# Three PSUM places of the decays, taken in turn over half tiles or over all tiles

### What is the reference?

```python
x = silu(causal_conv(x, conv_w, conv_b))          # 128 channels
delta = softplus(einsum(dt, dt_w) + dt_b)
A = -exp(A_log)                                   # 128 channels x 16 states
def step(h, inp):
    u_t, d_t, B_t, C_t = inp
    dA = exp(d_t[..., None] * A)                  # the decay
    h = dA * h + (d_t * u_t)[..., None] * B_t[:, None, :]
    y = einsum('bdn,bn->bd', h, C_t)
    return (h, y)
y = scan(step) + u * D
y = y * silu(z); return y @ out_w.T
```

### What was edited?

The places are counted on over the borders of the tiles: `place_of(turn, h, q)` is `(32 turn + 16h + q) % 3`, with turn the number of the tile modulo 3, which each engine's program passes down (the loop body holds 6 tiles). So every decay follows the one three pairs earlier in its place. Before, at the start of a tile, decay 0 followed pair 14, decay 1 pair 15 and decay 2 pair 13; now they follow pairs 13, 14 and 15, as they did and do at the border inside a tile. The waits and the zero columns follow from that.

```diff
--- before.py
+++ after.py
@@ -70,14 +70,15 @@
     return sum(1 for n in range(q) if n not in BY_POOL)
 
 
-def place_before(h, q):
-
-    order = [(g, n) for g in range(2) for n in range(PAIRS)]
-    at = order.index((h, q))
-    for back in range(1, len(order)):
-        g, n = order[at - back]
-        if PLACE[g][n] == PLACE[h][q]:
-            return g, n, (h - g) % 2 if back < PAIRS + q else 2
+def place_of(turn, h, q):
+
+    return (2 * PAIRS * turn + PAIRS * h + q) % DECAY_RING
+
+
+def place_before(q):
+
+    n = q - DECAY_RING
+    return n % PAIRS, int(n < 0)
 
 
 def pool_before(q):
@@ -108,7 +109,6 @@
 
 
 DECAY_RING = 3
-PLACE = [[(PAIRS * h + q) % DECAY_RING for q in range(PAIRS)] for h in range(2)]
 GATHER = (4, 8, 12)
 
 
@@ -232,16 +232,19 @@
 
         def over_tiles(engine, body, tail):
 
-            body(0, None, 0, 0)
+            def turn(i):
+                return i % DECAY_RING
+
+            body(0, None, 0, 0, turn(0))
             with engine.Fori(0, (TILES - 2) // ROUND) as k:
                 for n in range(ROUND):
-                    body(ROUND * k + 1 + n, 0, 0, 0)
-            body(TILES - 1, 0, 0, 1)
-            body(TILES, 0, 1, 1)
+                    body(ROUND * k + 1 + n, 0, 0, 0, turn(1 + n))
+            body(TILES - 1, 0, 0, 1, turn(TILES - 1))
+            body(TILES, 0, 1, 1, turn(TILES))
             with engine.Fori(0, (TILES - 2) // ROUND) as k:
                 for n in range(ROUND):
-                    body(ROUND * k + TILES + 1 + n, 1, 1, 1)
-            body(2 * TILES - 1, 1, 1, None)
+                    body(ROUND * k + TILES + 1 + n, 1, 1, 1, turn(TILES + 1 + n))
+            body(2 * TILES - 1, 1, 1, None, turn(2 * TILES - 1))
             tail(2 * TILES)
 
         def units(i, prev, cur, nxt):
@@ -339,7 +342,7 @@
             for m in range(ROW - 1):
                 load_c(0, m)
 
-            def body(i, prev, cur, nxt):
+            def body(i, prev, cur, nxt, turn):
                 for U, h, w_prev, w_next, w_next2 in units(i, prev, cur, nxt):
                     rows = numbered(i, h, nxt)
                     taken = {(s.kind, s.d): after for s, _, _, after in rows}
@@ -577,10 +580,10 @@
                     nc.scalar.activation(e_one[:, :], e_one[:, :], ACT.Identity, scale=-1.0,
                                          bias=1.0).then_inc(s_soft, 1)
 
-            def make_decay(U, h, s, q):
+            def make_decay(U, h, s, q, turn):
                 m, j = group_of(q)
-                place = decay[PLACE[h][q]]
-                _, n, back = place_before(h, q)
+                place = decay[place_of(turn, h, q)]
+                n, back = place_before(q)
                 if n in BY_POOL:
 
                     at_least(act, s_state, 2 * PAIRS * (U - back) + 2 * n + 2)
@@ -625,7 +628,7 @@
             for part in range(4):
                 softplus(1, part, 15)
             for q in range(AHEAD):
-                make_decay(0, 0, 0, q)
+                make_decay(0, 0, 0, q, 0)
 
             def take(s, use, before, U, h, w_prev, w_next, w_next2):
                 if s.kind == "z" and w_next2 is not None:
@@ -651,16 +654,16 @@
                     at_least(act, s_store, 16 * (U - 1))
                     take_out(w_prev == 1)
 
-            def body(i, prev, cur, nxt):
+            def body(i, prev, cur, nxt, turn):
                 for U, h, w_prev, w_next, w_next2 in units(i, prev, cur, nxt):
                     rows = numbered(i, h, nxt)
                     taken = {(s.kind, s.d): after for s, _, _, after in rows}
                     for q in range(PAIRS):
                         ahead = q + AHEAD
                         if ahead < PAIRS:
-                            make_decay(U, h, cur, ahead)
+                            make_decay(U, h, cur, ahead, turn)
                         elif w_next is not None:
-                            make_decay(U + 1, 1 - h, w_next, ahead - PAIRS)
+                            make_decay(U + 1, 1 - h, w_next, ahead - PAIRS, turn + h)
                         for s, use, before, _ in rows:
                             if s.act == q:
                                 take(s, use, before, U, h, w_prev, w_next, w_next2)
@@ -705,7 +708,7 @@
                 nc.vector.tensor_tensor(e_log[:, px(d)], p_bank[:, :], u[h][:, px(d)],
                                         ALU.mult).then_inc(s_evac, 1)
 
-            def scan(U, h, q, d):
+            def scan(U, h, q, d, turn):
                 if d == FWD:
                     dve.wait_ge(s_decay, PAIRS * U + q + 1)
                     dve.wait_ge(s_drive, PAIRS * U + q + 1)
@@ -716,7 +719,7 @@
                     at_least(dve, s_read_g, (NG + 1) * (U + last // NG) + last % NG + 1)
                     out = state[:, (NG * h + n) % STATE_RING, :]
                 else:
-                    out = decay[PLACE[h][q]][:, :]
+                    out = decay[place_of(turn, h, q)][:, :]
                 step = 1 if d == FWD else -1
                 to = out[:, px(d)]
                 if q == SHARED and d == REV:
@@ -724,11 +727,11 @@
                     at_least(dve, s_read_g, (NG + 1) * U)
                     to = state_half[:, :]
                 nc.vector.tensor_tensor_scan(to[:, ::step],
-                                             decay[PLACE[h][q]][:, px(d)][:, ::step],
+                                             decay[place_of(turn, h, q)][:, px(d)][:, ::step],
                                              drive[:, q % DRIVE_RING, px(d)][:, ::step], 0.0,
                                              ALU.mult, ALU.add).then_inc(s_state, 1)
 
-            def read_state(U, h, q):
+            def read_state(U, h, q, turn):
 
                 m, j = group_of(q)
                 dve.wait_ge(s_c[m], 16 * (U + 1))
@@ -736,7 +739,7 @@
                 at_least(dve, s_ysum, ROW * U + m - 1)
                 part = px(FWD) if q == SHARED else slice(0, WIDE)
                 dve.wait_ge(s_state, 2 * PAIRS * U + 2 * q + (1 if q == SHARED else 2))
-                nc.vector.tensor_tensor(read[:, q % READ_RING, part], decay[PLACE[h][q]][:, part],
+                nc.vector.tensor_tensor(read[:, q % READ_RING, part], decay[place_of(turn, h, q)][:, part],
                                         c_rep[:, m, part], ALU.mult).then_inc(s_read_v, 1)
 
             def gate(U, h, z_taken, projected):
@@ -756,15 +759,15 @@
                 rows = numbered(i, 0, nxt) if h == 1 else numbered(i - 1, 1, 0)
                 return [use for s, use, _, _ in rows if s.kind == kind][-1]
 
-            def body(i, prev, cur, nxt):
+            def body(i, prev, cur, nxt, turn):
                 for U, h, w_prev, w_next, w_next2 in units(i, prev, cur, nxt):
                     for q in range(PAIRS):
-                        scan(U, h, q, FWD)
+                        scan(U, h, q, FWD, turn)
                         if q > 0 and q - 1 not in BY_POOL:
-                            read_state(U, h, q - 1)
-                        scan(U, h, q, REV)
+                            read_state(U, h, q - 1, turn)
+                        scan(U, h, q, REV, turn)
                         if q == PAIRS - 1:
-                            read_state(U, h, q)
+                            read_state(U, h, q, turn)
                         if q == GATE and not (prev is None and h == 0):
 
                             z_taken = FIRST_TAKEN - 2 + TAKEN * (U - 1)
```

### What does the profiler show before the change?

How to read it: one execution, slowest core, us unless ns; L and a number is a source line. 1 busy time by engine, 2 the same in 40 slices (tenths; PEclk the granted TensorE clock), 3 DMA queues, 4 the chain that set the end, 5 groups by cost and what they waited for, 6 DMA issues and landing times. The chain is left out here.

```text
span 27985.0 us, 284715 instructions
## 1 busy us (share of the span) xinstructions
PE 18123.9 (65%) x62778; PEld 5245.1 (19%) x62778; DVE 25924.2 (93%) x24107; ACT 16971.9 (61%) x23653; POOL 25531.3 (91%) x11268
## 2 busy tenths in 40 slices
PE   6666666666666666666666666666666666666572
PEld 1111111111111111111111111111111111111120
DVE  8999999999999999999999999999999999999321
ACT  6666666666666666666666666666666666665232
POOL 8999999999999999999999999999999999999000
PEclk8888888888888888888888888888888888887786
DMA  5555555555555555555555555555555555555967
GB/s 188 200 199 200 199 199 199 197 198 199 199 200 199 200 197 200 199 197 197 198 199 199 200 199 199 198 200 197 196 199 199 200 199 199 198 199 182 186 131 179
DMA packets 1915003, 5473.38 MB, mean 196 GB/s; under 512 B 214002, under 2 KB 642818, under 8 KB 1901458
## 3 DMA queue, kind: packets, MB, share of 16 engines
q1 hardware_dynamic: 1912968, 5451.83, 57.5%
HBM read 4644.92 MB, written 805.60 MB: 195 GB/s over the span
## 5 line engine op out<-in xcount | busy, mean ns | idle before, releaser
L793 POOL TENSOR_TENSOR drive<-du_rep,b_rep 128x1024 f32<-128x1024 f32 x8192 | 19125.7, 2363 | 314.6 <-DVE state L726 186.1
L726 DVE TENSOR_TENSOR_SCAN decay<-decay,drive 128x512 f32<-128x512 f32 x10752 | 12618.1, 1211 | 127.9 <-POOL drive L793 65.0
L596 ACT ACTIVATE decay<-delta_rep,a_neg 128x1016 f32<-128x1016 f32 x8192 | 8994.7, 1106 | 594.0 <-DMA delta_rep<-delta_spread 465.9
L450 PE MATMUL y_bank<-read,sel_f 128*32 128x512 f32 x32768 | 5366.0, 786 | 2009.7 <-DVE gated L748 1800.0
L739 DVE TENSOR_TENSOR read<-decay,c_rep 128x1024 f32<-128x1024 f32 (+1 forms) x5632 | 6490.4, 1152 | 0.0
L726 DVE TENSOR_TENSOR_SCAN state<-decay,drive 128x512 f32<-128x512 f32 x5120 | 6164.5, 1204 | 0.4 <-ACT decay L596 0.2
L806 POOL TENSOR_TENSOR read<-state,c_rep 128x1024 f32<-128x1024 f32 x2560 | 6040.9, 2360 | 0.1
L592 ACT COPY decay<-zeros 128x8 f32<-128x8 f32 x5632 | 946.2, 168 | 6944.2 <-DVE read L739 6897.3
L427 PE MATMUL p_bank<-e_one,sel_f 128*128 128x512 f32 x2048 | 1607.6, 877 | 2801.9 <-ACT e_one L577 2610.8
L414 PE MATMUL p_bank<-u,to_dt 128*128 128x512 f32 x2048 | 1527.4, 836 | 1898.7 <-ACT vpos L540 1252.7
L404 PE MATMUL p_bank<-xt,taps 128*128 128x512 f32 x4096 | 2082.3, 630 | 1002.1 <-ACT u L535 521.0
(11 more groups left out here) (109 smaller groups left out, 14258.1 us busy)
## 6 DMA issues: line engine op xcount, KB each, us to landing
du_rep<-du_spread SPq DMA_DIRECT2D x2048, 512.0 KB, 6.2
delta_rep<-delta_spread SPq DMA_DIRECT2D x2048, 512.0 KB, 5.5
b_rep<-bc_spread SPq DMA_DIRECT2D x2048, 512.0 KB, 7.6
c_rep<-bc_spread SPq DMA_DIRECT2D x2048, 512.0 KB, 4.3
du_spread<-e_log SPq DMA_DIRECT2D x512, 512.0 KB, 2.7
delta_spread<-e_one SPq DMA_DIRECT2D x512, 512.0 KB, 3.6
xt<-in_xs SPq DMA_DIRECT2D x1024, 128.0 KB, 3.5
bc_spread<-bc SPq DMA_DIRECT2D x1024, 64.0 KB, 1.6
```

Of the source, the lines that this page charges most:

```text
L450: mm = nc.tensor.matmul(y_bank[32 * j:32 * j + 32, :], gather, read[:, (ROW * m + j) % READ_RING, px(d)], start=(m == 0 and d == FWD), sto ...
L596: nc.scalar.activation(inner(place[:, :]), inner(delta_rep[:, j, :]), ACT.Exp, scale=a_neg[s][:, ROW * j + m:ROW * j + m + 1]).then_inc(s_ ...
L726: nc.vector.tensor_tensor_scan(to[:, ::step], decay[PLACE[h][q]][:, px(d)][:, ::step], drive[:, q % DRIVE_RING, px(d)][:, ::step], 0.0, AL ...
L793: nc.gpsimd.tensor_tensor(drive[:, q % DRIVE_RING, :], du_rep[h][:, j, :], b_rep[:, m, :], ALU.mult).then_inc(s_drive, 1)
```

### What were the times without the change?

| | us |
|---|---|
| time, median of 3 runs | 27994.34 |
| lowest, highest | 27989.97, 27999.26 |
| span of the profiled execution | 27985.0 |
| VectorE (DVE) busy in it | 25924.2 (93%) |
| GpSimd (POOL) busy | 25531.3 (91%) |
| TensorE (PE) busy | 18123.9 (65%) |
| ScalarE (ACT) busy | 16971.9 (61%) |

### What happened to the run time?

New time over old: 0.9922, so faster.

The changed kernel takes 27776.14 us (median of 4, 27768.75 to 27779.95) against 27992.15 us for the kernel before (median of 4; 27994.34 was the median of three of them), a ratio of 0.9922 with a 95% interval of 0.9908 to 0.9936: 216 us less. The profiled span went from 27985.0 to 27767.2 us, 217.8 us less. L705 of before is L708 of after, L793 is L796, L592/L596 are L595/L599 and L577 is L580.

The account below looks back on a forecast made before the run. GpSimd was taken to bound the kernel, with about 240 us idle in the scan stage, of which 220 were counted on: 27994 - 220 = 27774 us. The forecast was 27775 us, between 27730 and 27880 us.

Parts of the forecast that it names:

- GpSimd sets the pace of the scan stage: Scan stage: GpSimd, busy 3962.82 of 4000 us, bounds it; its 0.93% idle, about 240 us, is the most better order can give.
- The wait for the read of state 14: Tile's border: ScalarE's 2.14 us wait before decay 0 delays softplus, TensorE's sum and the copy; VectorE waits 2.16 us before L705.
- the forecast 2.14: Tile's border: the us ScalarE sits until VectorE has read decay 14's place, which the change was to remove from the chain.
- 240 us, counted as 220: Scan stage: GpSimd's idle time, not VectorE's 345.6 us of waits, comes back; 220 us counted on.
- VectorE then has slack: Scan stage after the change: VectorE has slack against GpSimd, so GpSimd's 240 us limits the gain.
- The danger named: Decay 2 waits for state 15's read: 0.5 us a tile, 256 tiles, 128 us, 28122 us; slower by over 0.2%: 0.03.

### Why was the prediction right?

The forecast was 27775 us. The change made the kernel 216 us faster (27992 to 27776 us, ratio 0.9922, interval 0.9908 to 0.9936). The main cause: at a tile's border ScalarE no longer waits about 2 us for VectorE's read of state 14 before it makes decay 0, and so no longer keeps the softplus behind it in its queue waiting; VectorE's product of delta and u (L705) and, through it, GpSimd had stood still for that softplus. This is shown. With that wait alone put back into the changed kernel, it took 27990.78 us, a ratio to the kernel before of 1.0006 (0.9996 to 1.0015); the kernel with its old places, and only two softplus parts moved ahead of the decays of the next tile, took 27779.15 us, ratio 0.9928 (0.9912 to 0.9945).

1. *GpSimd sets the pace of the scan stage, so its idle time is the most that can come back.* Right. In a stretch of 4000 us GpSimd was busy 3962.82 us before and 3993.97 us after. Its waits, one of 75 us at the kernel's start left out, fell from 237.9 to 38.5 us. With VectorE's work cut by 256 us the changed kernel took 27749.92 us, ratio 0.9920, which can't be told from 0.9922; with GpSimd's cut by 504 us it took 27609.43 us, ratio 0.9866. The Trainium skill's Perfetto Trace Analysis (Identifying the Most-Contended Engine) names the engine with the highest occupancy as the one to work on. By the shares of the whole span that would have been VectorE, 93% to 91%; only the stretch inside the stage, 3934.39 us to 3962.82 us, gives GpSimd, and the two cuts bear the stretch out.

2. *The wait for the read of state 14 delays the last softplus part, then TensorE's sum, ScalarE's copy and VectorE's product of delta and u (L705).* Right. The last softplus part started 1.63 us behind the tile's first scan before and 0.44 us ahead of it after, a shift of 2.07 us against the forecast 2.14; the 2.16 us wait before that product is gone at the traced border, and all such waits fell from 345.6 to 40.7 us, 26.7 of them one wait at the start.

3. *Of VectorE's 345.6 us of waits before that product, only GpSimd's idle time comes back: 240 us, counted as 220.* Right in size; that the forecast came within 2 us is luck, since the 20 us taken off 240 were given no reason. The first to the last product of delta and u spanned 25718.8 us before and 25505.5 us after, 213.3 us less; what follows it took 2215.9 and 2211.6 us, another 4.3 us. Of the 213.3 us, 199.4 are GpSimd's waits before drives, and 1.9 its one wait for the state of a pair that both engines multiply (3.2 to 1.3 us). The rest, some 12 us, is about what its busy time fell by, 25531.3 to 25520.0 us: an instruction's record overlaps the next by some 0.04 us in the median where no wait lies between them, and there were 244 fewer waits. VectorE's waits fell by more than the kernel's time. GpSimd works up to three drives ahead, in a ring of four, and at the traced border of before VectorE stood still for 2.16 us and GpSimd, some 18 us later, for only 0.52 us; that this buffer took up the rest at all borders is argued and not tested.

4. *VectorE then has slack.* Right, but thin. GpSimd's work could fall by 504 us and bring only some 160 us; then VectorE was 99.7% busy (3987.95 of 4000 us) and bound the stage.

5. *The danger named: decay 2 must wait for the read of state 15.* It didn't bite. At the traced border that read had ended at 10064.82, the zero copy of decay 2 followed back to back on the softplus at 10065.24, and its exponential then waited 1.16 us for delta by DMA. ScalarE's waits for that DMA grew from 465.9 to 593.6 us, and VectorE's waits for decays before scans into SBUF from 0.2 to 81.3 us. Their price in the time is at most the 38.5 us that GpSimd still waited.

The gain looks like one of PSUM room, but no room was needed for it. The Trainium skill's Perfetto Trace Analysis (Optimization Strategy) says that consistent bubbles on the engine that should be saturated can mean too little SBUF or PSUM for the next tile. The trace agrees so far as the bubble hung on a PSUM place that was not yet free; but the kernel gained as much (ratio 0.9928) with the places left as they were and two softplus parts moved in ScalarE's order.

### What carries over to other kernels?

When an engine waits for a buffer, ask what stands behind it in its queue: the work that is late may be another chain's, as the softplus was here, and moving that ahead of the wait was worth as much here as freeing the buffer (ratios 0.9928 and 0.9922). A ring numbered afresh at a tile's border, with a count that the ring's size doesn't divide, makes some steps there tighter than all the others: with 32 decays a tile and three places, decays 0 and 1 followed a decay only two pairs earlier, and the one wait of decay 0 cost 216 us. Count the gain by the idle time of the engine that sets the pace in that stage (240 us here), not by the longest list of waits (345.6 us), and look for that engine in a stretch of the stage and not in the page's shares.

### What did the runs show of the hardware?

GpSimd did not slow down when VectorE had less idle time beside it. VectorE went from 3934.39 to 3968.13 us busy in 4000, yet GpSimd's whole busy time was 25531.3 us before and 25520.0 us after, and its products of 128 x 1024 that follow one another without a wait start 2.31 us apart in the median of both traces. The length of a single record misleads here: for the drives it rose from 2359 to 2364 ns in the median and from 2363 to 2389 ns in the mean, but the longer records overlap their successors. The Trainium skill's GPSIMD Engine Reference (Specifications) says that the SBUF interface shared with VectorE is contended by VectorE instructions with two SBUF inputs or in a mode that uses two ports. In the scan stage VectorE's scans and products read one of their two large inputs from PSUM, and the unchanged 2.31 us agree with it. No run here has two large SBUF inputs on VectorE beside a busy GpSimd, so the other side of that rule isn't shown.
